# Attention with residual and layer norm: the last group's k split placed ahead of the turned probabilities, and its last two pairs' probabilities transposed by TensorE

## The diff under test

Only code of the last group and of the tail behind it differs. In the last stage (pair 5), DVE, ACT and POOL handle k of pair 5 before the turned probabilities of pair 3 instead of behind them. The probabilities of pairs 4 and 5 no longer go through DRAM: PE transposes each 128x128 of them as float32 against the identity into the four projection banks, ACT rounds the hi part from the bank, DVE subtracts for the lo part, and PE multiplies with v. Pair 4 gets its own hi and lo buffers, in the place that the turned-block buffer had. The probabilities of these two pairs lie in rows (half, graph, column) instead of in blocks. In the tail the first half of the statistics moves ahead of the masking of pair 5.

```diff
--- before.py
+++ after.py
@@ -158,8 +159,12 @@
         pT_lo = in_piece(0, 512, 512, F16, "p (h g n) -> p h g n", h=2, g=GB)
 
         probs = in_piece(0, 1024, 1024, F32, "p (j h g b) -> p j h g b", j=4, h=2, g=GB)
+        late_probs = in_piece(0, 1024, 1024, F32, "p (h g n) -> p h g n", h=2, g=GB)
         p_mixed = in_piece(0, 2048, 1024, F32, "p (j h g b) -> p j h g b", j=4, h=2, g=GB)
         p_turned = in_piece(0, 3072, 1024, F32, "p (j h g b) -> p j h g b", j=4, h=2, g=GB)
+
+        late_hi = in_piece(0, 2048, 512, F16, "p (h g n) -> p h g n", h=2, g=GB)
+        late_lo = in_piece(0, 2560, 512, F16, "p (h g n) -> p h g n", h=2, g=GB)
 
         p_moved = nc.dram_tensor("p_moved", [4, BLOCK, 4, 2 * GB * BLOCK], F32, kind="Internal").ap()
         y_odd = within(C, 4, F32, "p (g d) -> p g d", g=GB)
@@ -279,6 +284,9 @@
         p_is_turned = sem("p_is_turned")
         pT_rounded = sem("pT_rounded")
         pT_split = sem("pT_split")
+        late_ready = sem("late_ready")
+        late_rounded = sem("late_rounded")
+        late_split = sem("late_split")
         attn_ready = sem("attn_ready")
         rinv_ready = sem("rinv_ready")
         attn_scaled = sem("attn_scaled")
@@ -322,6 +330,22 @@
             at = (w - 1) * D + n * P
             return part[:, :, at:at + P]
 
+        def probs_of(i, hp, half, g):
+
+            if i is END and hp >= PAIRS - 2:
+                return late_probs[:, half, g, :].rearrange("p (j b) -> p j b", b=BLOCK)
+            return probs[:, :, half, g, :]
+
+        def late_ps(hp, half):
+
+            return proj_ps[2 * (hp - (PAIRS - 2)) + half]
+
+        def late_pT(hp):
+            return (late_hi, late_lo) if hp == PAIRS - 2 else (pT_hi, pT_lo)
+
+        def late_nth(hp, half):
+            return 2 * (hp - (PAIRS - 2)) + half + 1
+
         def since(engine, semaphore, value):
 
             if not (isinstance(value, int) and value <= 0):
@@ -405,7 +429,7 @@
                 scored = stage_before(i, hp, 1, first)
                 if hp == PAIRS - 1 and not first:
                     store_y(i.before())
-                if scored:
+                if scored and not (last and hp == PAIRS - 1):
                     move_probs(*scored)
                 if hp == 0 and not last:
                     load_adj(i)
@@ -437,7 +461,6 @@
             group(Group(GROUPS - 3, 0, 1))
             group(Group(GROUPS - 2, 0, 0), far=False)
             group(END, last=True)
-            move_probs(END, PAIRS - 1)
             for part in range(2):
                 sp.wait_ge(normed, GROUPS + part)
                 sp.dma_start(out_g[GROUPS - 1][:, 2 * part:2 * part + 2, :], y[1][:, 2 * part:2 * part + 2, :])\
@@ -480,10 +503,13 @@
                     if summed:
                         for half in range(2):
                             add_to_y(*summed, half)
+                    if last and hp == PAIRS - 1:
+                        qk_rest(i, hp, 1)
                     if turned:
                         for half in range(2):
                             pT_rest(*turned, half)
-                    qk_rest(i, hp, 1)
+                    if not (last and hp == PAIRS - 1):
+                        qk_rest(i, hp, 1)
 
             pool.memset(ident[:, :], 0.0).then_inc(ident_zeroed, 1)
             pool.wait_ge(ident_zeroed, 1)
@@ -507,9 +533,6 @@
             for hp in range(PAIRS - 3, PAIRS):
                 for half in range(2):
                     add_to_y(END, hp, half)
-                if hp + 1 < PAIRS:
-                    for half in range(2):
-                        pT_rest(END, hp + 1, half)
 
         @block.tensor
         def _(pe):
@@ -574,15 +597,26 @@
                 pe.matmul(attn_ps[0][:, ALL_AT:], ones_b[:, :], diag[:, 0, :], start=True, stop=True)\
                   .then_inc(x_spread, 1)
 
-            def attend(i, hp, half):
-                pe.wait_ge(pT_split, halves(i, hp, half))
+            def transpose_late(hp, half):
+                pe.wait_ge(exp_ready, halves(END, hp, half))
+                pe.wait_ge(proj_free, tiles(END, TILES - BANKS + 2 * (hp - (PAIRS - 2)) + half))
+                for g in range(GB):
+                    done = pe.transpose(late_ps(hp, half)[:, g * N:(g + 1) * N], late_probs[:, half, g, :], ident[:, :])
+                done.then_inc(late_ready, 1)
+
+            def attend(i, hp, half, late=False):
+                if late:
+                    pe.wait_ge(late_split, late_nth(hp, half))
+                else:
+                    pe.wait_ge(pT_split, halves(i, hp, half))
+                hi, lo = late_pT(hp) if late else (pT_hi, pT_lo)
                 since(pe, attn_scaled, halves(i, hp, half) - 2)
                 if hp % (PAIRS // 2) == 0 and half == 0:
                     pe.wait_ge(proj_free, tiles(i, V_AT[(GB - 1, 2 * hp // PAIRS)]))
                 h = 2 * hp + half
                 for g in range(GB):
                     to = attn_ps[half][:, g * VS:g * VS + HD + 1]
-                    p_hi, p_lo = pT_hi[:, half, g, :], pT_lo[:, half, g, :]
+                    p_hi, p_lo = hi[:, half, g, :], lo[:, half, g, :]
                     pe.matmul(to, p_hi, v_hi[:, g, h, 0:HD + 1], start=True, stop=False)
                     pe.matmul(to[:, 0:HD], p_hi, v_lo[:, g, h, :], start=False, stop=False)
                     done = pe.matmul(to, p_lo, v_hi[:, g, h, 0:HD + 1], start=False, stop=True)
@@ -632,10 +666,17 @@
             pe.matmul(score_ps[1][:, :], ones_b[:, :], diag[:, :, :].rearrange("p a b -> p (a b)"),
                       start=True, stop=True).then_inc(w_spread, 1)
             each_group(pe, group)
+            for half in range(2):
+                transpose_late(PAIRS - 2, half)
             scores(END, PAIRS - 1)
-            for hp in range(PAIRS - 3, PAIRS):
-                for half in range(2):
-                    attend(END, hp, half)
+            for half in range(2):
+                attend(END, PAIRS - 3, half)
+            for half in range(2):
+                attend(END, PAIRS - 2, half, late=True)
+            for half in range(2):
+                transpose_late(PAIRS - 1, half)
+            for half in range(2):
+                attend(END, PAIRS - 1, half, late=True)
 
         @block.scalar
         def _(act):
@@ -690,7 +731,7 @@
                 act.wait_ge(max_lifted, halves(i, hp, half))
                 for g in range(GB):
                     at = half * GB + g
-                    done = act.activation(probs[:, :, half, g, :], probs[:, :, half, g, :], ACT.Exp,
+                    done = act.activation(probs_of(i, hp, half, g), probs_of(i, hp, half, g), ACT.Exp,
                                           bias=lifted[:, at:at + 1], scale=-1.0)
                 done.then_inc(exp_ready, 1)
 
@@ -700,6 +741,14 @@
                 since(act, attn_ready, halves(i, hp, half) - 2)
                 act.activation(pT_hi[:, half, :, :].rearrange("p g (j b) -> p j g b", b=BLOCK),
                                p_turned[:, :, half, :, :], ACT.Copy).then_inc(pT_rounded, 1)
+
+            def late_hi_of(hp, half):
+                act.wait_ge(late_ready, late_nth(hp, half))
+                if hp == PAIRS - 1:
+                    act.wait_ge(attn_ready, halves(END, PAIRS - 3, half))
+                act.activation(late_pT(hp)[0][:, half, :, :],
+                               late_ps(hp, half)[:, :].rearrange("p (g n) -> p g n", n=N),
+                               ACT.Copy).then_inc(late_rounded, 1)
 
             def stds(i, graphs, part):
                 act.wait_ge(var_ready, i.count(1, part + 1))
@@ -728,10 +777,13 @@
                 if scored:
                     for half in range(2):
                         exps(*scored, half)
+                if last and hp == PAIRS - 1:
+                    qk_rounded(i, hp, 1)
                 if turned:
                     for half in range(2):
                         pT_hi_of(*turned, half)
-                qk_rounded(i, hp, 1)
+                if not (last and hp == PAIRS - 1):
+                    qk_rounded(i, hp, 1)
                 if first and 1 <= hp < PAIRS - 1:
                     round_piece(W_Q, hp + 1)
                     round_piece(W_K, hp + 1)
@@ -749,11 +801,11 @@
             round_piece(W_K, 0)
             each_group(act, group)
             for half in range(2):
+                late_hi_of(PAIRS - 2, half)
+            for half in range(2):
                 exps(END, PAIRS - 1, half)
             for half in range(2):
-                pT_hi_of(END, PAIRS - 2, half)
-            for half in range(2):
-                pT_hi_of(END, PAIRS - 1, half)
+                late_hi_of(PAIRS - 1, half)
             for part in range(2):
                 stds(END, range(2 * part, 2 * part + 2), part)
 
@@ -959,17 +1011,24 @@
                 dve.transpose(p_turned.rearrange("p j h g b -> p (j h g b)"),
                               p_mixed.rearrange("p j h g b -> p (j h g b)")).then_inc(p_is_turned, 1)
 
```

(30 more changed lines are left out.)

## The program it belongs to

```python
q = split_heads(x @ Wq + bq); k = split_heads(x @ Wk + bk); v = split_heads(x @ Wv + bv)
scores = einsum('bhqd,bhkd->bhqk', q, k) / sqrt(64) + beta * adj
scores = where(adj > 0, scores, -9e15)
probs = softmax(scores, axis=-1)
out = layernorm(x + einsum('bhqk,bhkd->bhqd', probs, v))   # eps 1e-5
```

## Where the time went without the edit

| | |
|---|---|
| median of 3 runs | 2636.72 us |
| profiled execution | 2634.95 us, span in the trace 2633.1 us |
| PE busy | 2565.5 us (97% of the span) |
| DVE, ACT, POOL busy | 2063.8 us (78%), 1375.0 us (52%), 1378.6 us (52%) |
| chain that ended last | PE 95%, DVE 3%, ACT 1% |
| granted PE clock, last of 40 slices | 0.7 of full speed (9 or more tenths in the 38 slices between the first and it) |
| L701, ACT rounds 128x512 probabilities | mean 621 ns |
| L693, ACT exponential of one 128x128 | mean 390 ns |
| L944, DVE reads a 128x512 projection bank | mean 807 ns |

### Profiler output for the unedited kernel

The page is one execution under the profiler, slowest core; times in us unless marked ns, Lnnn a source line. Parts: engine busy times, 40 slices in busy tenths (PEclk is TensorE's granted clock), DMA queues, the critical chain, the costliest instruction groups (busy, mean ns, idle before and its releaser), DMA issues.

```text
span 2633.1 us, 63180 instructions
## 1 busy us (share of the span) xinstructions
PE 2565.5 (97%) x20795; PEld 1388.6 (53%) x20795; DVE 2063.8 (78%) x6463; ACT 1375.0 (52%) x3284; POOL 1378.6 (52%) x1296
## 2 busy tenths in 40 slices
PE   4999999999999999999999999999999999999995
PEld 2455555555555555555555555555555555555553
DVE  7877787877787877787877788777878777778765
ACT  2555455555455555455555555554555554555553
POOL 1455554555554555545555445555545555545554
PEclk7999999999999999999999999999999999999997
DMA  7435555445554455554455554455554455544533
GB/s 194 97 109 153 156 154 142 114 139 157 157 157 128 122 145 157 155 148 131 121 151 154 155 147 120 128 153 156 154 145 115 135 157 157 157 123 121 151 129 113
DMA packets 583174, 372.23 MB, mean 141 GB/s; under 512 B 400288, under 2 KB 524192, under 8 KB 582880
## 3 DMA queue, kind: packets, MB, share of 16 engines
q1 hardware_dynamic: 582704, 367.87, 50.2%
q0 software_dynamic: 176, 0.40, 0.1%
HBM read 217.19 MB, written 150.99 MB: 140 GB/s over the span
## 4 chain that ended last, share of the span: by engine, by line
PE 95%; DVE 3%; ACT 1%; DMA 0%; issue 0%; POOL 0%; SPq 0%; DVEq 0%; POOLq 0%; ACTq 0%
PE proj_ps L527 19%; PE proj_ps L529 19%; PE proj_ps L528 19%; PE proj_ps L545 9%; PE proj_ps L546 9%; PE proj_ps L547 9%; PE score_ps L560 6%; PE attn_ps L586 2%; PE attn_ps L588 2%; PE attn_ps L587 2%; DVE w_lo L769 0%; DVE w_max L764 0%; ACT w_raw L693 0%; DVE w_raw L972 0%; DMA x_in<-in_x_dram 0%
## 5 line engine op out<-in xcount | busy, mean ns | idle before, releaser
L458 POOL TENSOR_TENSOR q_lo<-qk,q_hi 128x512 f16<-128x512 f32 x192 | 221.9, 1156 | 752.1 <-ACT q_hi L656 752.1
L472 POOL TENSOR_TENSOR w_raw<-w_raw 128x512 f16<-128x512 f32 x384 | 436.1, 1157 | 211.5 <-ACT w_raw L701 211.5
L693 ACT ACTIVATE w_raw<-w_raw,lifted 128x128 f32<-128x128 f32 x1536 | 490.7, 390 | 12.4
L972 DVE CUSTOM_DVE_ANT_0 w_raw<-score_ps,mask,s_back 128x128 f32<-128x128 f32 x1536 | 431.5, 346 | 44.5 <-PE score_ps L560 41.1
L656 ACT ACTIVATE q_hi<-qk 128x512 f16<-128x512 f32 x192 | 121.0, 630 | 641.7 <-DVE qk L944 641.7
L527 PE MATMUL proj_ps<-xT_even,w_hi 128*128 128x512 f16 x1152 | 438.2, 380 | 10.0 <-DVE w_lo L769 10.0
L529 PE MATMUL proj_ps<-xT_even,w_lo 128*128 128x512 f16 x1152 | 438.1, 380 | 0.0
L528 PE MATMUL proj_ps<-xT_even,w_hi 128*128 128x512 f16 x1152 | 437.7, 380 | 0.0
L527 PE MATMUL proj_ps<-w_raw,w_hi 128*128 128x512 f16 x1152 | 436.7, 379 | 0.0
L529 PE MATMUL proj_ps<-w_raw,w_lo 128*128 128x512 f16 x1152 | 436.6, 379 | 0.0
L528 PE MATMUL proj_ps<-w_raw,w_hi 128*128 128x512 f16 x1152 | 436.5, 379 | 0.0
(11 more groups left out here) (121 smaller groups left out, 5262.2 us busy)
## 6 DMA issues: line engine op xcount, KB each, us to landing
p_moved<-w_raw SPq DMA_DIRECT2D x768, 128.0 KB, 2.3
w_raw<-p_moved SPq DMA_DIRECT2D x192, 512.0 KB, 3.3
x_in<-in_x_dram SPq DMA_DIRECT2D x128, 384.0 KB, 6.2
y_even<-in_x_dram SPq DMA_DIRECT2D x16, 1536.0 KB, 9.2
w_raw<-in_x_dram SPq DMA_DIRECT2D x16, 1536.0 KB, 8.2
out_dram<-y_even SPq DMA_DIRECT2D x16, 1536.0 KB, 7.0
out_dram<-w_raw SPq DMA_DIRECT2D x15, 1536.0 KB, 8.3
adj_in<-in_adj_dram SPq DMA_DIRECT2D x32, 256.0 KB, 3.5
```

The source lines that it names most:

```text
L458: pool.tensor_tensor(lo[:, hp % 2, :], qk32[:, is_k, :], hi[:, hp % 2, :], ALU.subtract).then_inc(qk_ready, 1)
L472: pool.tensor_tensor(lo, p_turned[:, :, half, :, :], hi, ALU.subtract).then_inc(pT_split, 1)
L693: done = act.activation(probs[:, :, half, g, :], probs[:, :, half, g, :], ACT.Exp, bias=lifted[:, at:at + 1], scale=-1.0)
L972: done = dve.tensor_tensor_reduce(probs[:, :, half, g, :], score_ps[half][:, rows].rearrange("p (j b) -> p j b", b=BLOCK), mask[:, i.parit ...
```

## A guess before measuring

PE bounds the 32 groups, a serial chain over all engines the tail. Statistics start 6.3 to 8.0 us earlier, at 2615.1 to 2616.8, then about 10 us unchanged: 2629.6 us, range 2627.4 to 2631.7.

## Measured

The kernel needs nearly the same time, 0.34% less.

The changed kernel takes 2626.78 us (median of 8 runs, 2626.12 to 2628.96) against 2636.28 us (8 runs, 2634.61 to 2637.52): ratio 0.9966, 95% interval 0.9956 to 0.9976. That is 9.5 us, where 7.1 us were forecast.

What follows compares the result with a forecast made beforehand.

Steps and rivals of the forecast that it cites:

- k's lo part starts 1.7 us earlier: Last stage: with k ahead of pair 3, its lo part, scores, masks and exponentials of pair 5 start about 1.7 us earlier.
- Pair 5's way through DRAM goes: Tail chain: pair 5's DRAM transfers of 2.26 and 3.28 us and the DVE transpose behind them all go.
- a queue on TensorE and VectorE stands in its place: Tail: pair 3's outputs end about 2608.3, then pair 4's second half, then pair 5's transposes until 2611.0 to 2612.7.
- TensorE's stretches behind the gap: PE in the tail: pair 4's second half needs 0.85 us; PE will have idled before pair 5's transposes.
- A transpose takes 0.22 us as at the start: PE, pair 5: eight transposes at 0.22 us each, priced from 12 in 2.82 us; twice that at half clock.
- the forecast's sum: Tail: the queue's parts added up, so that the statistics start at 2615.1 to 2616.8 instead of 2623.08.
- Each subtract from a bank costs 0.77 us: DVE in the tail: two new subtracts from the banks, about 0.77 us each, come ahead of pair 3's outputs.
- The rival, in which a slow queue on TensorE eats the gain: Tail: low-clock transposes and PE's order make the queue as long as the DRAM trip; 2642 us; chance of slower 0.02.

Runs made afterwards that it cites:

- the four experiments: Kernel before with k first, 2633.69 us; changed kernel with old order, 2628.65 us; changed kernel with only pair 5 transposed by TensorE, 2627.93 us; kernel before with fillers, 2635.42 us.
- the transposes alone: Changed kernel with the old order in the last stage, k of pair 5 behind pair 3's turned probabilities; 2628.65 us, ratio 0.9973.

## Looking back

### Why the direction was right and the gain came out larger

The main cause of the 9.5 us is that pair 5's probabilities no longer cross DRAM between their exponential and their product with v. Times here are from the read of the last q projection by VectorE (the anchor) to the last statistics, which follow the last product: 30.11 us before, 28.10 with k put first alone, 22.31 with pair 5 transposed by TensorE besides, 20.72 with pair 4 as well (the full change). The three steps are 2.01, 5.79 and 1.59 us, together 9.39; the middle one is the largest. It also holds the move of the first half of the statistics ahead of pair 5's masks, which took up to 1.84 us out of pair 4's way (an estimate from VectorE's rows, not separated by a run); some 3.9 us or more are left for pair 5's way, still the largest part. The prediction had no term for this move.

- k's lo part starts 1.7 us earlier, and with it what follows of pair 5. Right: from the anchor GpSimd's subtract for k began at 8.73 us (2601.70) before and at 7.05 (2600.93) after, 1.68 us earlier. Put in alone, this order brought 2.01 us.
- Pair 5's way through DRAM goes, and a queue on TensorE and VectorE stands in its place. Right. With k first alone, pair 5's exponentials ended at 2608.38 and its first product with v began at 2618.53, 10.15 us later; in the changed kernel these are 2607.83 and 2611.27, 3.44 us. The trip's last write landed 2.26 us and its read 3.28 us after issue in the kernel before. The Trainium skill, on the page "DMA: Bandwidth & Descriptors", section "Anatomy of one DMA", puts a fixed cost of about 2.0 us on each DMA of GpSimd's own path. These DMAs are issued by SyncE and not on that path; 2.26 us for 128 KB is close to it, but no run here splits it into a fixed part and a rest.
- TensorE's stretches behind the gap were left at the lengths of the kernel before, the scores of pair 5 at 1.48 us and pair 4's second half at 0.85 us, and TensorE was said to have idled before pair 5's transposes. The half clock did come at those transposes (0.50 from 2609 on), but for the stretches ahead of them this step failed. In the kernel before the granted clock was 0.50 when pair 5's scores came, after 4.80 us in which TensorE did nothing. In the changed kernel pair 4's transposes lie in that gap, the clock was 1.00 until about 2609.0, the scores took 0.88 us on the chain instead of 1.48, and pair 5's transposes began 0.51 us behind VectorE's last output of pair 3 instead of 0.85. The kernel before, with 24 transposes that nobody reads put into the gap and nothing else changed, also had 0.88 us and the clock at 1.00; its stretch to the statistics fell by 0.67 us. With pair 4 sent through DRAM and no transposes in the gap, the scores took 1.48 us again.
- A transpose takes 0.22 us as at the start, and twice that at half clock. This step failed too: the doubling was wrong. Pair 5's eight, at 0.50 for nearly all of the time, took 1.87 us; the forecast's sum had 1.76 to 3.52, so its lower end, meant for a full clock, was the price at half clock. At 1.00 eight took 1.04 us (pair 4) and 24 took 2.78 us (those that nobody reads). The row read, 12 transposes in 2.82 us, lay at a granted clock of 0.50 by its trace, and its pace is that of pair 5's.
- Each subtract from a bank costs 0.77 us. A little too much: the two of pair 4 took 1.20 us together on the chain.

Put together: VectorE ended pair 3's outputs 14.45 us after the anchor, where the forecast's sum had 15.33 (0.88 us less: about 0.6 from the clock at the scores, 0.34 from the subtracts). From there to the end of pair 5's transposes it was 2.38 us, where the sum had 2.6 to 4.4, so 1.1 us less than its middle: 0.34 at pair 4's second half and 0.77 at the transposes. From there to the statistics it was 3.89 us, where the sum had 4.1 (1.41 instead of 1.6 to the second half's matmuls, and 2.48 behind them, as forecast). These 2.2 us make up the difference between the middle of the sum (22.98 us) and 20.72. The two steps that failed are thus of about one size: some 0.9 us for the stretches left at half clock, 0.77 for the doubled price. The rival, in which a slow queue on TensorE eats the gain and the time is 2642 us, had no sum behind that time; from pair 5's exponentials to its first product it was 3.44 us in place of 10.15.

How much of pair 4's 1.59 us is the clock and how much its shorter way is not separated; the scores alone account for 0.60 of it.

### What to carry to other kernels

Before a duration is carried from one stretch of a trace to another, read the granted clock of both: a price taken at half clock must not be doubled again. In a drained tail, a transfer through DRAM behind the last producer is the thing to take out, and the trip of the step ahead of it may be mostly hidden, as pair 4's was. Work put into an engine's gap has a second effect beside its own, so count what follows it at the clock that it leaves behind.

### What the runs showed of the hardware that was not expected

Float32 transposes of 128x128 at full clock start every 0.11 us: (2.78 - 0.27)/23 us for 24 of them, 0.27 being one record's length. At 0.50, for all but its start, the eight of pair 5 give (1.87 - 0.42)/7 = 0.21 us, 0.42 being one record's length there.

Float32 transposes alone went with a clock that stayed full: 24 of them, then 2.2 us of idling, and the scores still had 1.00. The Trainium skill, on the page "TensorE: Matmul & The Clock Gate", section "Part 4: PE-mode transpose", says that transposes do not count as work for the clock in the same way as matmuls. The run with the transposes that nobody reads does not agree where a full clock is to be kept: without them the clock was 0.50 at the same scores, with them 1.00. Whether transposes alone can raise it from 0.50, no run here shows.

The granted clock at the start of a trace is not to be taken at its word. The same 12 transposes took 2.82 us in the trace before, where the clock is given as 0.50, and in the trace after and those of the four experiments, where it is given as 1.00. PE's timeline and the stretch, after (the stretch ends 0.05 us before the last transpose does):

```profile
14.23 2.82 PE L591 MATMUL proj_ps<-ident,x_in 128*128 128x128 f32 x12 [3.37 <-DVE xT_even L866]
```

```profile
12.00:17.00 5.00, 2.77 (x12) 2.40 (x12) 3.39 (x6) 4.63 (x8) 0.00 (x0) 1.00 1.08 365
```

The same page, section "Seeing it yourself", warns that the clock events of a trace can be unreliable. Here the pitch of the instructions speaks for 0.50: (2.82 - 0.42)/11 = 0.22 us, as in the tail at 0.50 and twice that at 1.00. That is an inference; what set the pace at the start was not tried. Further, the clock went up again inside the tail in two runs: 0.94 from 2613 to 2616 us with the transposes alone, and 1.00 from 2606 to 2608 us where only pair 5 was transposed. What decides when it rises was not tried.
